# The last residual addition of a decoder: on GpSimd, or by accumulating DMAs in DRAM

### Which function is being tuned?

```python
def _act_fake_quant(x, clip_factor):
    scale = jax.nn.sigmoid(clip_factor) * jnp.max(jnp.abs(x)) / QMAX
    return jnp.clip(_ste_round(x / scale), -QMAX - 1.0, QMAX) * scale
...
    xq = _act_fake_quant(x, clip_x[0])
    gate = jnp.einsum('bsh,ih->bsi', xq, _weight_fake_quant(w_gate))
    up = jnp.einsum('bsh,ih->bsi', xq, _weight_fake_quant(w_up))
    h = _act_fake_quant(jax.nn.silu(gate) * up, clip_down[0])
    return jnp.einsum('bsi,hi->bsh', h, _weight_fake_quant(w_down))
...
x = x + _L1_ffn_ref(x, ...)
return x
```

### Which lines change?

The rows of x are stored to the output at the start of the phase, before anything was added to them. In the second pass VectorE writes the scaled result into one of four buffers in place of two, and GpSimd issues a DMA that adds the buffer to the output rows in DRAM. GpSimd's `tensor_tensor` is gone, and so is the wait of the stores for it. VectorE waits for the accumulating DMA of four tiles before in place of the addition of two tiles before. The end waits for all accumulating DMAs.

```diff
-        s_ract, s_rdve, s_hcl, s_hq, s_out, s_ps, s_sum, s_store = (m.sem(n) for n in (
-            "ract", "rdve", "hcl", "hq", "outp", "ps", "sum", "store"))
+        s_ract, s_rdve, s_hcl, s_hq, s_out, s_ps, s_store = (m.sem(n) for n in (
+            "ract", "rdve", "hcl", "hq", "outp", "ps", "store"))
+        s_added = [m.sem(f"added{k}") for k in range(4)]
...
-        scaled = norm[:, 12 * DEEP:12 * DEEP + 2 * SUBS, :].rearrange("p (k j) e -> p k j e", k=2)
+        scaled = norm[:, 12 * DEEP:12 * DEEP + 4 * SUBS, :].rearrange("p (k j) e -> p k j e", k=4)
...
             for t in range(NTILE):
-                sp.wait_ge(s_sum, t + 1)
                 sp.dma_start(out_view[:, t * SUBS:t * SUBS + SUBS, :], G.X[:, t * SUBS:t * SUBS + SUBS, :])\
                     .then_inc(s_store, 16)
             sp.wait_ge(s_store, 16 * NTILE)
+            for k in range(4):
+                sp.wait_ge(s_added[k], 16 * (NTILE // 4))
...
                 if k == DOWN["sum"]:
                     pool.wait_ge(s_ps, t + 1)
-                    xs = G.X[:, t * SUBS:t * SUBS + SUBS, :]
-                    pool.tensor_tensor(xs, xs, scaled[:, t % 2, :, :], ALU.add).then_inc(s_sum, 1)
+                    if t == 0:
+                        pool.wait_ge(s_store, 16 * NTILE)
+                    pool.dma_start(out_view[:, t * SUBS:t * SUBS + SUBS, :], scaled[:, t % 4, :, :],
+                                   accum_op=ALU.add).then_inc(s_added[t % 4], 16)
...
                     dve.wait_ge(s_out, t + 1)
-                    need(dve, s_sum, t - 1)
-                    dve.tensor_tensor(scaled[:, t % 2, :, :], pt[t % 2][:, :, :], spread(rows[:, :], [P, SUBS, D]),
+                    need(dve, s_added[t % 4], 16 * (t // 4))
+                    dve.tensor_tensor(scaled[:, t % 4, :, :], pt[t % 2][:, :, :], spread(rows[:, :], [P, SUBS, D]),
                                       ALU.mult).then_inc(s_ps, 1)
```

### What does the profiler show before the change?

How to read it: one execution, slowest core, us unless ns; L and a number is a source line. 1 busy time by engine, 2 the same in 40 slices (tenths; PEclk the granted TensorE clock), 3 DMA queues, 4 the chain that set the end, 5 groups by cost and what they waited for, 6 DMA issues and landing times. The chain is left out here.

```text
span 1482.2 us, 29729 instructions
## 1 busy us (share of the span) xinstructions
PE 1237.6 (84%) x10839; PEld 961.4 (65%) x10843; DVE 1151.9 (78%) x3266; ACT 868.4 (59%) x1786; POOL 620.2 (42%) x870
## 2 busy tenths in 40 slices
PE   5789999999995999997557777786699999995544
PEld 4658787878774677775346656574588888873223
DVE  4479999999993899997353545434699999994998
ACT  4545665656652555552133443443899999973765
POOL 3225555455552555553000202022488888871015
PEclk9979999999998999997556777777799999996865
DMA  6000000000001000000500000000000000000003
GB/s 150 1 1 2 2 2 2 2 2 2 2 1 39 22 23 19 23 16 10 179 1 1 2 1 2 2 3 15 4 15 16 15 15 16 19 9 0 1 22 92
DMA packets 36465, 27.74 MB, mean 19 GB/s; under 512 B 3900, under 2 KB 35554, under 8 KB 36322
## 3 DMA queue, kind: packets, MB, share of 16 engines
q1 hardware_dynamic: 34032, 23.35, 5.5%
q10 hardware_dynamic: 2290, 2.50, 0.5%
HBM read 21.64 MB, written 4.19 MB: 17 GB/s over the span
## 5 line engine op out<-in xcount | busy, mean ns | idle before, releaser
L1027 POOL TENSOR_TENSOR g_var_eps<-g_mv,g_eps 128x8 f32<-128x8 f32 x8 | 1.6, 203 | 291.2 <-DVE g_mv L1278 291.2
L474 PEld LDWEIGHTS a_p<-a_xdt,a_mix 64*64 64x64 f32 x2048 | 62.6, 135 | 26.0 <-issue 26.0
L605 DVE SCALAR_TENSOR_TENSOR a_cv<-a_pad,a_convh,a_th 128x256 f32<-128x256 f32 x128 | 75.4, 612 | 3.5 <-ACT a_th L357 2.6
L1554 PE MATMUL d_p<-d_hc,e_gate_up 128*128 128x256 f32 x256 | 68.9, 393 | 0.3
L448 PE MATMUL a_p<-a_mix,a_after 128*128 128x512 f32 x128 | 68.4, 617 | 0.8 <-ACT a_mix L363 0.8
L1563 PE MATMUL d_p<-e_down,d_mm 128*128 128x128 f32 x512 | 67.7, 275 | 0.9 <-DVE d_mm L1654 0.9
L474 PE MATMUL a_p<-a_xdt,a_mix 64*64 64x28 f32 x2048 | 66.0, 217 | 1.5 <-POOL a_xdt L271 1.4
L1563 PEld LDWEIGHTS d_p<-e_down,d_mm 128*128 128x128 f32 x512 | 64.7, 192 | 2.9 <-DVE d_mm L1654 1.3
L1547 PE MATMUL d_p<-d_hc,e_gate_up 128*128 128x256 f32 x256 | 66.0, 380 | 0.0
L624 DVE TENSOR_TENSOR a_mix<-a_mix,a_gm 128x512 f32<-128x512 f32 x64 | 64.6, 1051 | 1.1
L1060 ACT ACTIVATE c_result<-c_p 128x1024 f32<-128x1024 f32 x32 | 31.0, 1021 | 57.1 <-PE c_p L1159 57.1
(11 more groups left out here) (292 smaller groups left out, 4224.7 us busy)
## 6 DMA issues: line engine op xcount, KB each, us to landing
g_X<-in_x SPq DMA_DIRECT2D x8, 512.0 KB, 8.7
b_ctxT<-in_ctxT SPq DMA_DIRECT2D x32, 128.0 KB, 2.0
c_f<-in_f SPq DMA_DIRECT2D x4, 1024.0 KB, 12.5
d_ctxT<-in_ctxT SPq DMA_DIRECT2D x32, 128.0 KB, 2.0
out_x<-g_X SPq DMA_DIRECT2D x16, 256.0 KB, 2.3
a_w_in<-in_w_in ACTq DMA_DIRECT2D x1, 516.0 KB
c_result<-in_wvT ACTq DMA_DIRECT2D x1, 512.0 KB, 5.4
c_result<-in_wout ACTq DMA_DIRECT2D x1, 512.0 KB, 7.6
```

The source lines that it names most:

```text
L474: ins = pe.matmul(flat(lo[:, :, :])[rows, at:at + HP], mix[rows, h, j, q, :], xdt[rows, h, j, HP * q:HP * q + HP], start=True, stop=True)
L605: dve.scalar_tensor_tensor(dst[:, h, c, :].rearrange("p (b s) -> p b s", b=BPT), pad[:, h, c, :, q:q + SEQ], convh[:, c, q:q + 1], src[:, ...
L1554: ins = pe.matmul(flat(half(hi, c)), gu[:, FC + 2 * n + c, :], hc[:, h, 1, :], start=True, stop=True)
```

### What were the times without the change?

| | before |
|---|---|
| median of 3 runs | 1481.66 us (1475.76 to 1485.26) |
| the profiled execution, its time | 1484.15 us |
| its span | 1482.2 us |
| busy share of the span: PE, VectorE (DVE), ScalarE (ACT), GpSimd (POOL) | 84%, 78%, 59%, 42% |
| second pass of the last phase, from the first rounding to the end of the span | 1429.29 to 1482.2 us |
| DMA share in 1440 to 1460 us / in 1400 to 1420 us | 0.31 / 0.00 |

### Did it help?

About level: a run takes 0.26% less time than it did.

| | before | after |
|---|---|---|
| median of 20 runs each | 1480.54 us (1475.76 to 1485.26) | 1475.78 us (1471.53 to 1482.29) |
| ratio after / before, 95% interval | | 0.9974 (0.9963 to 0.9986) |
| profiled execution: its time, its span | 1484.15, 1482.2 us | 1477.83, 1476.0 us |
| first addition of GpSimd in the whole kernel starts at | 7.13 us | 10.93 us |
| start of the last phase's first 0.20 us operation on GpSimd to the start of its first reduction | 5.8 us | 6.2 us |

The kernel became 0.26% faster: about 3.9 us of 1480.5 by the ratio, between 2.1 and 5.5 us by its interval. The stretch that the change was aimed at became 9.2 us shorter. More than half of that was given back elsewhere.

The account below looks back on a forecast made before the run. The prediction took VectorE as the limit in the last phase's second pass (47.3 us of operations in 47 us). Sum: 1482 - 8.6 + 2.6 = 1476 us, range 1467 to 1503 us.

Parts of the forecast that it names:

- The step on the gain: Last phase, second pass: removing GpSimd's addition returns at most 8.6 us of VectorE's clip; the rounding may return a little more.
- The step that the early stores cost nothing: Last phase: the early stores move to the first pass, whose DMA is idle, and cost nothing.
- The step on the price of an accumulating DMA: Second pass: each of 16 accumulating DMAs takes 1.8 us per tile, below VectorE's 2.4 us pace, and 4.6 us to land.
- The slower rival: Second pass: issue or DRAM work takes 4 us per tile, VectorE waits for buffers, 1504 us; slower by over 1%: 0.27.
- The step that failed: Kernel's end: the last addition (1.26 us) and 3.8 us after it give way to one issue and accumulate, about the same.
- The 2.6 us put back: Second pass: 2.6 us taken off the gain for GpSimd's work of issuing DMAs, which may still get in VectorE's way.

### Why was the prediction right, and where its steps were not?

The main cause of the faster time: GpSimd's addition and VectorE's clip and rounding had been making each other wait, and the addition is gone. It took the second pass of the last phase from 47.8 to 38.6 us, 9.2 us. With the accumulating DMAs left out and an addition of the same size put back that no one waits for, the pass took 47.8 us again; without that addition it took 37.8 us. That the kernel as a whole gained only 3.9 us has two main causes: its tail, from the end of the last scaling to the end of the span, grew by 2.0 us, and the first matmul of line 412, at the kernel's start, came 3.1 us later.

- The forecast of 1476 us, no change beyond 1%, was met: 1475.78 us. It took off 8.6 us for the clip and put back 2.6 us. That it came out so close is in part luck. The gain was 3.9 us by the ratio (2.1 to 5.5) against some 6 us forecast; what was given back came mostly from places that the forecast did not name; and the median of before, 1481.66 us of 3 runs, was 1480.54 us over 20.
- The step on the gain was right in mechanism and near in size: the clip gave 7.5 us (23.7 to 16.2) in place of 8.6, and the rounding, named as perhaps a little more, gave 1.6 us. Together 9.1 us, which is the pass's gain.
- The step that the early stores cost nothing was nearly right: they lie in the first pass. The head of the phase, from its first operation on GpSimd to its first reduction, took 6.2 us in place of 5.8 in the changed kernel, and 5.9 to 6.2 us in four variants of it that also store x at the start of the phase, so 0.1 to 0.4 us more.
- The step on the price of an accumulating DMA was mis-sized: 1.8 us per tile and 4.6 us to land, an estimate that doubled the plain store; it took 2.5 us per tile and 5.1 us to land. The slower rival, in which the DMAs take 4 us per tile, VectorE waits for one of the four buffers and the time is 1504 us, did not come true: no wait of VectorE for a buffer shows in the trace, and the DMAs left out altogether shorten the pass by only 0.8 us. With GpSimd's 16 DMAs as plain stores they took 0.9 us per tile and 2.9 us to land. Of the 2.2 us of landing between the two, 1.0 us is GpSimd's longer issue (1.93 us against 0.93 at the median) and the rest lies behind the issue.
- The step that failed is that the tail, in which one issue and one accumulate replace the last addition and its store, stays "about the same". It rose from 5.1 to 7.2 us (by 2.0 us before rounding): the issue began 0.4 us later than the addition had, the data took 1.0 us longer behind it, and the end of the span in which no data move any more was 0.6 us longer. The forecast's own figures said as much in part: 4.6 us to land is 1.0 us more than the 1.26 us of the addition and the 2.3 us of the store together.
- The 2.6 us put back were meant for GpSimd's issuing in VectorE's way, and no row gave that size. It cost at most 0.8 us. What was put back in truth was 2.0 us of tail, 0.4 us at the head of the phase, and 3.1 us that the forecast had no term for: the first addition of GpSimd in the kernel started at 10.93 us in place of 7.13 us. With a 128x1 addition behind the last reduction over partitions it started at 6.68 us and the median was 1472.68 us, 3.1 us below the changed kernel's. The sum -9.2 + 2.0 + 0.4 + 3.1 = -3.7 us agrees with the 3.9 us of the ratio.

### What carries over to other kernels?

An engine off the critical path can lengthen the instructions of the one that is on it: compare the shortest and the median duration of one line, and see whose instructions lie beside the long ones, before counting its work as free. When an operation is taken out, look also at what it did besides its result: here the additions had quietly paid for GpSimd's return from the reduction to plain operations, in a gap of some 6.6 us in which it waited for VectorE anyway. A DMA that adds in DRAM moves work off an engine, but the last one stands behind all work, and there nothing runs beside its slower landing: the tail grew by 2.0 us.

### What did the runs show of the hardware?

- GpSimd's switch between the reduction over partitions and plain operations: a 128x1 addition put behind the last reduction started 6.67 us after it, with nothing to wait for in the trace. The Trainium skill names such a cost in "GPSIMD Engine Reference", section "Instruction dispatch": the first call of a newly loaded operation pays some 6 us of code loading with no instruction in the profile. The 6.67 us lie near it; that the wait is code loading is not seen in the trace itself.
- The wait seems to carry over from one execution to the next. In all three kernels that ended without a plain operation on GpSimd after the last reduction, it stood at the start of the profiled execution, where the first addition came at 10.93 to 10.95 us and the first matmul of the next step at 15.7 us; in the four that ended with additions or had the 128x1 addition behind the reduction, these came at 6.64 to 7.13 us and at 12.4 to 12.6 us. That the code of one execution is what the next one finds is argued from this pattern, not seen directly.
- A wait of the same kind stands ahead of the phase's first reduction in all seven kernels, 5.6 to 6.0 us in which GpSimd waits for nothing that the trace shows. In the kernel before VectorE waits 3.0 us for that reduction, in the changed one 3.5 us. The change leaves this in place.
- An accumulating DMA of 256 KB went out in 528 packets (8448 / 16) where a plain store issued by GpSimd from the same buffers took 80 (1280 / 16), and held GpSimd for 1.72 us in place of 0.90. The number of packets alone does not make the price: SyncE's plain stores before went out in 536 packets each (8573 / 16) and kept the 16 engines busy for 0.9 us, the accumulating ones for 2.5 us.
- Beside VectorE's clip, GpSimd's issue of an accumulating DMA grew from 1.28 us at its shortest to 1.93 us at the median, while the clip's median was 1.044 us, against 0.960 us where GpSimd did nothing. This fits an issue that mostly waits and hardly blocks, unlike the addition, with which the clip's median was 1.902 us.
